# Attention scores: two heads' first halves ahead of their second halves in each step's matmuls

### Which function is being tuned?

```python
q = _rope(q, d_rope)
k = _rope(k, d_rope)
scores = jnp.einsum('bhqd,bhkd->bhqk', q, k) / jnp.sqrt(jnp.float32(kc))
p_attn = jax.nn.softmax(scores, axis=-1)
out = jnp.einsum('bhqk,bhkd->bhqd', p_attn, v)
...
return _proj(Wo, bo, out)
```

### Which lines change?

The four matmuls of each sort of a step are numbered 0 (first head, first half), 1 (first head, second half), 2 (second head, first half) and 3. They are issued in the order 0, 2, 1, 3, turned and plain ones by turns as before. The waits and the semaphore increments stay with the numbers: the wait for the second exponential of the step before stands ahead of the turned matmul 2, the two increments that release the exponentials are on the turned matmuls 1 and 3, and the one that releases the row maximum is on the plain matmul 3.

```diff
                     wait_count(pe, s["max_taken"], (n + 1) * STEPS + p - 1)
-                for at in range(4):
+
+                for at in (0, 2, 1, 3):
                     if turned:
                         if at == 2:
                             wait_count(pe, s["exp_done"], 2 * (STEPS * (n + k) + t))
```

### Where does the old version spend its time?

One profiled execution on the slowest core, in us unless ns is written; L12 is line 12 of the kernel. 1 busy time (PEld: TensorE's weight loads), 2 busy tenths in 40 slices (PEclk: granted clock), 3 DMA queues, 4 the chain that ended last, 5 costly groups with the idle time before them and its releaser, 6 DMA issues. The chain is left out here.

```text
span 1419.6 us, 31672 instructions
## 1 busy us (share of the span) xinstructions
PE 1328.3 (94%) x9954; PEld 1014.0 (71%) x9955; DVE 924.6 (65%) x1689; ACT 755.8 (53%) x1461; POOL 686.0 (48%) x853
## 2 busy tenths in 40 slices
PE   4899999999999589999999999999977999999998
PEld 3555555555555368888878888888876788888887
DVE  7799999999998278767654333333335666665553
ACT  0477777777778544432343333333336566756642
POOL 7577777777773147542667222310044554445210
PEclk9999999999999889999999999999966999999999
DMA  3222222222221122113743223241131111011000
GB/s 104 83 78 84 84 85 83 74 83 85 83 74 38 37 79 101 61 53 127 232 149 110 84 95 96 67 141 52 41 105 33 30 46 34 29 44 41 6 16 31
DMA packets 85891, 105.53 MB, mean 74 GB/s; under 512 B 11249, under 2 KB 76145, under 8 KB 85425
## 3 DMA queue, kind: packets, MB, share of 16 engines
q1 hardware_dynamic: 75344, 70.38, 15.6%
q0 software_dynamic: 10464, 34.09, 7.6%
HBM read 53.05 MB, written 23.99 MB: 54 GB/s over the span
## 5 line engine op out<-in xcount | busy, mean ns | idle before, releaser
L469 ACT ACTIVATE e_t<-st_ps 128x512 f32<-128x512 f32 x512 | 278.3, 597 | 103.1 <-PE st_ps L557 99.5
L407 DVE TENSOR_REDUCE row_max<-s_ps 128x4 f32<-128x1024 f32 x256 | 311.5, 1219 | 21.0 <-PE s_ps L562 19.1
L557 PE MATMUL st_ps<-q_st,k_st 32*128 32x256 f32 x1024 | 159.7, 332 | 6.2 <-DMA q_st<-m_rows 3.2
L584 PE MATMUL o_ps<-e_t,v_st 128*32 128x256 f32 x2048 | 165.2, 395 | 0.1
L562 PE MATMUL s_ps<-k_st,q_st 32*128 32x256 f32 x1024 | 157.3, 341 | 5.3 <-DVE row_max L407 3.6
L557 PEld LDWEIGHTS st_ps<-q_st,k_st 32*128 32x128 f32 x1024 | 105.6, 186 | 55.5 <-issue 39.7
L1795 POOL DMA_INDIRECT gathered_tail<-sorted_results,result_at x64 | 71.1, 1111 | 125.2 <-POOLq L2321 107.1
L2061 DVE TENSOR_TENSOR h_all_tail<-silu_tail,u_ps_tail 128x512 f32<-128x512 f32 x64 | 43.9, 685 | 118.5 <-ACT silu_tail L1910 57.5
L1457 DVE TENSOR_TENSOR h_all_moe<-silu_moe,u_ps_moe 128x512 f32<-128x512 f32 x71 | 48.8, 688 | 109.8 <-PE u_ps_moe L1631 107.4
L1662 PE MATMUL y_ps_moe<-w_all_moe,xt_hi_moe 128*128 x568 | 115.2, 285 | 1.9 <-DVE xt_lo_moe L1451 1.9
L1124 ACT COPY y_sb_moe<-y_ps_moe 128x256 f32<-128x256 f32 x71 | 26.4, 372 | 155.8 <-PE y_ps_moe L1662 155.8
(11 more groups left out here) (341 smaller groups left out, 3606.7 us busy)
## 6 DMA issues: line engine op xcount, KB each, us to landing
k_st<-k_part SPq DMA_DIRECT2D x96, 128.0 KB, 2.1
q_st<-q_part SPq DMA_DIRECT2D x96, 128.0 KB
stage_moe<-in_experts POOLq DMA_DIRECT2D x21, 512.0 KB, 4.3
rows_in_moe<-sorted_rows SPq DMA_DIRECT2D x71, 128.0 KB, 2.1
sorted_results<-y_sb_moe SPq DMA_DIRECT2D x71, 128.0 KB, 1.7
c_in<-in_ctx SPq DMA_DIRECT2D x32, 128.0 KB, 2.2
x_sb<-in_x SPq DMA_DIRECT2D x32, 128.0 KB, 2.1
xn_moe<-in_ctx SPq DMA_DIRECT2D x8, 512.0 KB, 4.2
```

What stands on the lines that cost most here:

```text
L407: nc.vector.tensor_reduce(out, s_ps[p % 2][:], AX_X, ALU.max).then_inc(s["max_taken"], 1)
L469: nc.scalar.activation(e_t[t % 4][:, b, :, :], st_ps[:, b, :, :], ACT.Exp, scale=float(DH) ** -0.5)\
L557: last = nc.tensor.matmul(out, w, moving, start=True, stop=True)
L584: last = nc.tensor.matmul(o_ps[32 * j:32 * j + 32, :], values[:, at:at + 32], e_t[(2 * u + j // 2) % 4][:, j % 2, half_, :], start=(half_ ...
```

### What were the times without the change?

| what | value |
|---|---|
| time, median of 3 runs | 1421.78 us (1419.31 to 1423.78) |
| the profiled execution | 1421.25 us |
| its span | 1419.6 us |
| TensorE (PE) busy | 1328.3 us, 94% |
| VectorE (DVE) busy | 924.6 us, 65% |
| ScalarE (ACT) busy | 755.8 us, 53% |
| GpSimd (POOL) busy | 686.0 us, 48% |
| granted TensorE clock, mean | 0.972 |

### What happened to the run time?

New time over old: 1.0051, so slower.

The changed kernel takes 1428.07 us (median of 6 runs, 1425.97 to 1433.78) against 1422.32 us for the kernel before (6 runs): a ratio of 1.0051, 95% interval 1.0029 to 1.0072. It is slower by some 6 us. The profiled execution spans 1426.4 us, against 1419.6 us.

A forecast was written before the change was run, and what follows sets the result against it. TensorE's order was taken to bound the attention stage, with VectorE and ScalarE close behind. A net gain of 0.2 to 0.5 us for each of 32 tiles, taken as 9 us in all, gave 1413 us, 8 in 10 between 1396 and 1434.

The forecast's parts named there:

- What bounds the stage: Attention stage, about 435 us: TensorE's order sets the pace, with little room beneath; VectorE busy 92.5 us of 100, ScalarE 77.
- The cost: Short attention steps: exponentials of 1.09 us plus about 0.45 us waiting make a 1.55 us loop, against 1.4 to 1.5.
- the sum: Attention stage, net of gain and cost: 0.2 to 0.5 us for each of 32 tiles, 6 to 16 us, taken as 9.
- The gain: Score tail of each of 256 steps, 0.43 us: shrinks 0.1 to 0.2 us, freeing 26 to 51 us of TensorE.
- The steps with projections gain: Attention steps with projections, near 2 us each: said to gain still, despite the longer loop; no separate size given.
- The other way round it: Attention steps: four groups don't stream together, later release costs 0.1 us in most steps; about 1440 us; slower given 0.27.

### Why was the prediction wrong?

The main cause first. A tile takes eight steps, and a step scores two heads, in halves: the turned scores go to ScalarE's exponentials, the plain ones to VectorE's row maximum. The new order issues the second head's first half second, so the wait for the second exponential of the step before now stands ahead of the first head's second half, and the first head's scores are whole, and released, only behind that wait. This stretches the loop of exponentials and turned scores from 1.25 us to 1.57 us where it is bare, and the short steps of a tile from 1.38, 1.43 and 1.48 us to 1.57 us. With the wait and the release at these places and the row groups in the old order, the steady steps had the same 1.57 us, and the kernel took 1434.65 us against 1422.99 (ratio 1.0093, 1.0068 to 1.0118), part of it because the granted clock fell in the last tile of that kernel (about 5.8 us in the profiled execution). Of the two, by the trace, the wait is what counts: in the changed kernel the second head's first half and the first head's second half start 0.01 us apart behind it (259.59 and 259.60). With the plain scores alone in the new order, and no wait moved, it took 1423.55 us, ratio 1.0006 (0.9994 to 1.0017).

The prediction was 1413 us, faster, against a measured 1428.07 us (ratio 1.0051, 1.0029 to 1.0072). Step by step:

- *What bounds the stage: TensorE's order, with ScalarE and VectorE close behind.* This held, in that TensorE's order decided the outcome. What binds the short steps, though, is the loop between TensorE and ScalarE, not the amount of TensorE's work. Over 400 us ScalarE's wait for the turned scores went from 84.9 to 94.2 us, and the stage became longer with it: the last exponential started 6.4 us later, the stages behind were equal to 0.4 us.
- *The cost: a later release makes a loop of about 1.55 us, which binds the short steps.* This held, in mechanism and size: 1.57 us. The row from which the prediction read the old release, 0.31 us behind the matmul, had a copy of ScalarE in the same gap (262.29, 0.38 us), so it didn't show the release by itself; a step in which ScalarE did wait has the same 0.31 us (257.44 to 257.75). What the sum missed is the end of the stage, where there is nothing else to do and steps had been at 1.25 us: the last 24 steps alone lost 1.7 us.
- *The gain: with four row groups streaming at once, the tail of a step's scores, 0.43 us from the second head's first matmul to the values' matmuls, shrinks by 0.1 to 0.2 us, 26 to 51 us of TensorE; in the sum 0.2 to 0.5 us gained a tile.* This is the step that failed: the tail didn't shrink, and a tile lost 0.15 us (13.56 to 13.71 us). The tail after is 0.43 us as before: the second head's two halves use the same row group, the second starts 0.22 us behind the first (259.59 and 259.81; before, 257.47 and 257.69), and the values' matmuls another 0.21 us later, in either order. A step that waits for nothing has nothing to gain either: it takes 0.44 us from its first score matmul to the values' matmuls in the old order and 0.43 us in the new, and with the scores issued three times a further pass of eight costs 0.235 and 0.234 us. The old order was already as fast. In such a step of the kernel before, four of the eight start within 0.02 us:

```profile
250.28 0.38 PE L557 MATMUL st_ps<-q_st,k_st 32*128 32x256 f32 x1
250.28 0.38 PE L562 MATMUL s_ps<-k_st,q_st 32*128 32x256 f32 x1
250.30 0.38 PE L557 MATMUL st_ps<-q_st,k_st 32*128 32x256 f32 x1
250.30 0.38 PE L562 MATMUL s_ps<-k_st,q_st 32*128 32x256 f32 x1
250.50 0.27 PE L557 MATMUL st_ps<-q_st,k_st 32*128 32x256 f32 x1
```

  The semaphores in the trace tell which these are: the two turned matmuls that start first carry no release, so they are the first halves of the two heads, and those with the releases, the second halves, come 0.22 us behind. That is so in all 98 steps of that trace, of 240 with both sorts of scores, that take less than 0.46 us from the first score matmul to the values'. Where the wait was already met, TensorE thus started the turned matmuls 0, 1, 2, 3 as 0, 2, then 1 and 3: the order that the change writes down. The prediction took the 0.43 us to be time in which the other two groups were idle and could be filled. But a pass that follows another costs 0.235 us, so about 0.2 us of a single pass goes to its start and to the change to the values' matmuls, in both orders.
- *The steps with projections gain.* They did, by 0.10 and 0.08 us, but not through the matmuls: with the wait moved and the old row order they gained the same 0.10 and 0.06 us, with the plain half of the new order alone 0.01 and -0.01 us. Step 8 of a tile, without a projection, gained 0.09 us with the wait moved, in either row order. It fits that slower short steps leave others time to catch up: TensorE's waits for VectorE's normalized output ahead of a projection went down in the waits from 60 to 460 us, before

```profile
PE misc L510 <- DVE a_sb L417: 5.8, 24, 0.3
...
PEld misc L510 <- DVE a_sb L417: 2.1, 4, 0.5
```

  and after

```profile
PEld misc L510 <- DVE a_sb L417: 1.6, 4, 0.4
```

  6.3 us less of waiting, about as much as these steps gained. So the prediction's plus sign for these steps was right for another reason than it gave.
- *The other way round it: the groups don't stream together, and the release costs 0.1 us in most steps, 1440 us.* The second half of this happened, but not in most steps: three of the eight lost 0.09 to 0.19 us, and the loss is 0.15 us a tile. The first half didn't: the groups do start together (254.60 to 254.61 for four), but they did so before as well.

The Trainium skill, "TensorE: Matmul & The Clock Gate", section "Measured speedup vs the span model", has four row tiles of 32 rows, packed, with 512 columns each, at 3.07 times the pace of one. The traces agree that groups run together, with four starts within 0.02 us, but this kernel had that before the change; the ratio itself no run here shows. The Trainium skill, "TensorEngine Tiling (Array Packing)", section "Tiling Modes", says that a change of the tiling mode drains the engine. The traces fit that, without showing that the drain is the cause: where the scores are issued three times, later score matmuls start about 0.12 us behind those before them, but from the last score matmuls to the values', which use groups of columns, it is 0.20 to 0.21 us (254.83 to 255.03 after, 250.52 to 250.73 before), in both orders.

What stays open: the runs moved the wait and the release together, and the turned half of the change alone was not run, so that it carries the whole loss is concluded from the plain half (no effect) and from the moved wait (the same steps).

### What carries over to other kernels?

When instructions are reordered, list for each wait and each release which instructions now stand behind it: here a wait that had protected one matmul came to stand ahead of a matmul on which another engine was waiting, and a loop of two engines grew by 0.32 us. Before pricing a gain from more concurrency, find out what the present order already overlaps: look at the start times of the instructions, since the order in which they start need not be the order in which they are issued, and price a pass by repeating it, since a single pass includes its start and the change to what follows. And look at the bare end of a stage, where a loop between two engines shows its true length.

### What did the runs show of the hardware that was not expected?

Matmuls of 32 rows by 256 columns in four row groups went at four in about 0.12 us, whether consecutive ones of a sort used the same group or another (0.235 us for eight in both orders). And matmuls overtook others that were issued earlier: in the kernel before, in all 98 steps that took less than 0.46 us from the first score matmul to the values', the second head's first half started ahead of the first head's second half, which uses the same row group as a matmul then under way (0.02 us against 0.22 us behind the step's first matmul).

The granted clock fell in one execution and not in another with nearly the same work: with the old row order and the moved wait TensorE was busy 3.69 of 4 us from 462 us on and 3.85 of the next 4 us, in which the clock fell, to 0.50 of its full speed (1.2 GHz) from 470 us on; in the changed kernel, at 3.70 and 3.83 us in the same stretches, it stayed at 1.00. The fall cost about 5.8 us. What decides it is not shown.
